# Five of sixteen products of a selective scan made in the turned layout, and the sum over states opened on TensorE

## The diff under test

Five steps of a group (2, 5, 8, 11, 14) make du x B in the turned layout, with positions on the partitions, where B is one number per partition for each block of 128 positions. TensorE turns the du tile once per group, in eight blocks of 128 x 128, through the PSUM tile of the spread B; ScalarE copies it to SBUF. For each of the five steps ScalarE multiplies the eight blocks by their column of B, and TensorE turns the eight products back into the PSUM tile that held the decay; the decay of those steps goes to an SBUF tile. GpSimd keeps three products with B (1, 7, 12), VectorE eight. The columns of B are turned in the branch stage. The turned tiles lie in the space of the gate, which is stored to DRAM in the branch stage and loaded in the output stage. TensorE opens the sum of a group with the skip term (a diagonal matrix) or with the y of the other direction, and ScalarE copies the sum out.

```diff
+    ON_TURN = (2, 5, 8, 11, 14)
+        du_t = gate[:, 0:T].rearrange("p (j d) -> p j d", d=C)
+        dbu_t = gate[:, T:3 * T].rearrange("p (a j d) -> p a j d", a=2, d=C)
+        da_sb = gate[:, 3 * T:4 * T]
...
 # branch stage, SyncE
+                    for q in range(Q):
+                        sp.wait_ge(st["z_done"], (q + 1) * NCH // Q)
+                        sp.dma_start(gate_kept[:, quarter(q)], gate[:, quarter(q)]).then_inc(st["gate_stored"], 16)
 # branch stage, VectorE
+                    def columns(q):
+                        dve.wait_ge(st["bc_turned"], q + 1)
+                        rows = turned_ps(q).rearrange("p j (c n) -> p j c n", n=2 * N)
+                        dve.tensor_copy(b_cols[:, q, :, :, :],
+                                        rows[:, :, :, ON_TURN[0]:ON_TURN[-1] + 1:ON_TURN[1] - ON_TURN[0]])\
+                           .then_inc(st["cols"], 1)
 # branch stage, TensorE
+                    def turn_group(q):
+                        pe.wait_ge(st["kept"], q + 1)
+                        if q >= 2:
+                            pe.wait_ge(st["cols"], q - 1)
+                        for j in range(T // C):
+                            last = pe.matmul(turned_ps(q)[:, j, :], cs[:, q % 2, j * C:(j + 1) * C], ident[:, :],
+                                             start=True, stop=True, is_transpose=True)
+                        last.then_inc(st["bc_turned"], 1)
...
 # scan stage
-            ON_POOL = (2, 5, 8, 11, 14)
+            ON_POOL = (1, 7, 12)
+            T_AT = 13.5
+            LEAD = 3
+            def decay_of(s):
+                return da_sb if on_turn(s) else flat(da_ps[s % 2])
 # scan stage, TensorE
+                    def turn_du(g):
+                        pe.wait_ge(st["du_done"], g + 1)
+                        for j in range(T // C):
+                            last = pe.matmul(b_ps[:, j // 4, j % 4 * C:(j % 4 + 1) * C],
+                                             du[:, g % 2, j * C:(j + 1) * C], ident[:, :],
+                                             start=True, stop=True, is_transpose=True)
+                        last.then_inc(st["du_turned"], 1)
+
+                    def turn_back(s):
+                        pe.wait_ge(st["dbu_t_done"], 2 * turn_until[s])
+                        if s >= 2:
+                            pe.wait_ge(st["scan_done"], s - 1)
+                        for j in range(T // C):
+                            last = pe.matmul(da_ps[s % 2][:, j // 4, j % 4 * C:(j % 4 + 1) * C],
+                                             dbu_t_of(s)[:, j, :], ident[:, :],
+                                             start=True, stop=True, is_transpose=True)
+                        last.then_inc(st["dbu_back"], 1)
+
+                    def begin_y(g):
+                        k = pieces[g][0]
+                        if g >= 1:
+                            pe.wait_ge(st["y_kept"], g)
+                        for j in range(2):
+                            if k < 2:
+                                pe.matmul(y_ps[:, j, :], ds_diag[:, k, :], src(g, j * BANK, BANK),
+                                          start=True, stop=False)
+                            else:
+                                pe.matmul(y_ps[:, j, :], ident[:, :], kept_y(g)[:, half_of(j)],
+                                          start=True, stop=False)
...
                     for s in range(S + LAG):
+                        if s + 1 < S and on_turn(s + 1):
+                            turn_back(s + 1)
                         for at in turns_between(s + 1, s + 2):
                             take(at)
                         if s >= LAG:
...
 # scan stage, ScalarE
+                    def keep_y(g):
+                        act.wait_ge(st["y_done"], N * (g + 1))
+                        act.activation(kept_y(g), flat(y_ps), ACT.Copy).then_inc(st["y_kept"], 1)
+
+                    def keep_du_t(g):
+                        act.wait_ge(st["du_turned"], g + 1)
+                        act.wait_ge(st["dbu_t_done"], 2 * TURNED * g)
+                        act.activation(du_t.rearrange("p j d -> p (j d)"), flat(b_ps), ACT.Copy)\
+                           .then_inc(st["du_t_kept"], 1)
+
+                    def times_b_t(s, half):
+                        if half == 0:
+                            act.wait_ge(st["du_t_kept"], s // N + 1)
+                            if turn_until[s] > 2:
+                                act.wait_ge(st["dbu_back"], turn_until[s] - 2)
+                        for j in range(4 * half, 4 * half + 4):
+                            last = act.activation(dbu_t_of(s)[:, j, :], du_t[:, j, :], ACT.Identity, scale=b_col(s, j))
+                        last.then_inc(st["dbu_t_done"], 1)
...
                     for s in range(S):
                         g, n = s // N, s % N
                         if s + 1 < S:
                             decay(s + 1)
                         if s >= 1:
                             carry_on(s - 1)
+                        if n == KEEP_AT and g >= 1:
+                            keep_y(g - 1)
+                        if s + LEAD - 1 < S and on_turn(s + LEAD - 1):
+                            times_b_t(s + LEAD - 1, 1)
                         for at in turns_between(s + 1, s + 2):
                             take(at)
+                        if s + LEAD < S and on_turn(s + LEAD):
+                            times_b_t(s + LEAD, 0)
...
 # scan stage, VectorE
-                        if n == KEEP_AT and g >= 1:
-                            keep_y(g - 1)
...
 # output stage, SyncE
+                    for q in range(QUARTERS):
+                        sp.dma_start(gate[:, quarter(q)], gate_kept[:, quarter(q)]).then_inc(st[f"gate_{q}"], 16)
```

More of the change, by code:

```diff
@@ L197, in layer0 @@
     PE_TAPS = 4
+    ON_TURN = (2, 5, 8, 11, 14)
+    TURNED = len(ON_TURN)
     normed = nc.dram_tensor("normed", [D, L], F32).ap()
@@ L202, in layer0 @@
     bc_rows = nc.dram_tensor("bc_rows", [DIRS * C, T], F32).ap()
+    gate_kept = nc.dram_tensor("gate_kept", [C, L], F32).ap()
     with ExitStack() as ctx:
@@ L214, in layer0 @@
         avg128 = sb("avg128", [C, C])
-        select = sb("select", [6 * N, 2 * N, C], BF16)
+        select = sb("select", [6 * N, N, C], BF16)
         taps = sb("taps", [C, 9])
@@ L227, in layer0 @@
         ds_sum = sb("ds_sum", [C, 2])
+        ds_diag = sb("ds_diag", [C, 2, C])
         a_neg = sb("a_neg", [C, DIRS * N])
@@ L243, in layer0 @@
         prod = sb("prod", [C, PROD_BUFS, T])
+        b_cols = sb("b_cols", [C, DIRS, PIECES * 2, 4, TURNED])
         carry = sb("carry", [C, N])
@@ L280, in window @@
             return pad[:, i * ROWS + dy:i * ROWS + dy + ROWS, dx:dx + W]
-        st = Stage(nc, "l0w", ["loaded", "prep", "comb"])
+        st = Stage(nc, "l0w", ["loaded", "prep", "comb", "ds_summed"])
         loads = [(ident, A["ident"]), (gavg, A["gavg"]), (centre64, A["centre64"]), (avg64, A["avg64"]),
@@ L318, in _ @@
                     dve.tensor_tensor(cv_w[:, m, :], in_x[:, :], cv_taps[:, m * C:(m + 1) * C], ALU.mult)
-                dve.tensor_copy(select[:, :, :].rearrange("p a b -> p (a b)"), ut[0:6 * N, :])
-                dve.tensor_tensor(ds_sum[:, :], ds[:, 0:2], ds[:, 2:4], ALU.add)
+                dve.tensor_copy(select[:, :, :].rearrange("p a b -> p (a b)"), ut[0:6 * N, 0:N * C])
+                dve.tensor_tensor(ds_sum[:, :], ds[:, 0:2], ds[:, 2:4], ALU.add).then_inc(st["ds_summed"], 1)
+                dve.wait_ge(st["ds_summed"], 1)
+                for k in range(2):
+                    dve.tensor_scalar(ds_diag[:, k, :], ident[:, :], ds_sum[:, k:k + 1], None, ALU.mult)
                 dve.wait_ge(st["comb"], 1)
@@ L425, in branch_stage @@
                                    "bc", "hi", "rest", "mid", "lo", "kept", "kept_stored_0", "kept_stored_1",
+                                   "gate_stored", "bc_turned", "cols",
                                    "hi_stored_0", "mid_stored_0", "lo_stored_0",
@@ L440, in group_flat, with turned_ps @@
                 return group_ps(q).rearrange("p a t -> p (a t)")
+            def turned_ps(q):
+                first = 2 + q % 2 * 2
+                return banks[:, first:first + 2, :].rearrange("p a (j r) -> p (a j) r", r=C)
             with nc.Block() as block:
@@ L454, in _ @@
                         sp.wait_ge(done, 16 * GROUPS // 2)
+                    sp.wait_ge(st["gate_stored"], 16 * Q)
                 @block.gpsimd
@@ L503, in _ @@
                     rest(1)
+                    columns(0)
                     rest(2)
                     low(1)
+                    columns(1)
                     rest(3)
                     low(2)
+                    columns(2)
+                    columns(3)
                     low(3)
@@ L547, in _ @@
                         group(q)
+                        turn_group(q - 1)
+                    turn_group(GROUPS - 1)
                 @block.scalar
@@ L575, in keep @@
```

(77 more changed lines are left out.)

13 lines of the change are left out of this document (2 added, 11 removed).

## The computation

```python
xs = jnp.stack([x1, x2, x1[:, :, ::-1], x2[:, :, ::-1]], axis=1)   # rows, columns, both backwards
x_dbl = jnp.einsum('bkdl,kcd->bkcl', xs, x_proj_w)
dts, Bsx, Csx = jnp.split(x_dbl, [R, R + N], axis=2)               # N = 16 states
delta = jax.nn.softplus(jnp.einsum('bkrl,kdr->bkdl', dts, dt_w) + dt_b[None, :, :, None])
A = -jnp.exp(A_logs).reshape(K, DI, N)                             # K = 4 directions, DI = 128
...
def step(h, inp):
    u_t, d_t, B_t, C_t = inp
    dA = jnp.exp(d_t[..., None] * A)
    h = dA * h + (d_t * u_t)[..., None] * B_t[:, :, None, :]
    return (h, jnp.einsum('bkdn,bkn->bkd', h, C_t))
_, ys = lax.scan(step, h0, (uT, dT, BT, CT))
return jnp.moveaxis(ys, 0, -1) + Dp[None, :, :, None] * u          # the skip term
...
y = out_y[:, 0] + inv_y[:, 0] + wh_y + invwh_y                     # the four directions are added
y = layer_norm(y, on_g, on_b) * jax.nn.silu(z)
```

## Baseline

| | before |
|---|---|
| median of three runs | 12838.01 us |
| the profiled execution's own time | 12825.34 us |
| its span | 12823.8 us |
| PE busy | 9550.1 us (74%) |
| DVE busy | 9324.0 us (73%) |
| ACT busy | 4802.6 us (37%) |
| POOL busy | 7833.8 us (61%) |
| mean granted TensorE clock | 0.885 of full speed |

### Its profile

How to read it: one execution, slowest core, us unless ns; L and a number is a source line. 1 busy time by engine, 2 the same in 40 slices (tenths; PEclk the granted TensorE clock), 3 DMA queues, 4 the chain that set the end, 5 groups by cost and what they waited for, 6 DMA issues and landing times. The chain is left out here.

```text
span 12823.8 us, 110083 instructions
## 1 busy us (share of the span) xinstructions
PE 9550.1 (74%) x34792; PEld 4417.7 (34%) x34792; DVE 9324.0 (73%) x6998; ACT 4802.6 (37%) x6992; POOL 7833.8 (61%) x3988
## 2 busy tenths in 40 slices
PE   6777776677677677767677777767788888886997
PEld 2222222223222222222222222222233333336997
DVE  6996997799699699699869969975565757572112
ACT  3443443444444344344334434445533334340000
POOL 3995994799599299589749959940063736360000
PEclk8898998888888789888888989888888989898998
DMA  3663663555455266466536636630132322221001
GB/s 125 203 204 138 204 206 123 182 204 194 146 206 203 97 205 206 136 206 204 176 123 206 207 136 205 204 107 26 34 96 79 90 82 86 82 78 41 2 1 54
DMA packets 547044, 1765.58 MB, mean 138 GB/s; under 512 B 76048, under 2 KB 113904, under 8 KB 545016
## 3 DMA queue, kind: packets, MB, share of 16 engines
q1 hardware_dynamic: 491096, 1606.51, 36.9%
q0 software_dynamic: 55296, 151.07, 4.0%
HBM read 1659.55 MB, written 97.53 MB: 137 GB/s over the span
## 5 line engine op out<-in xcount | busy, mean ns | idle before, releaser
L886 POOL TENSOR_TENSOR s_prod<-s_hs,s_cs 128x1024 f32<-128x1024 f32 x2048 | 4903.2, 2416 | 392.6 <-PE p_banks L729 337.9
L729 PE MATMUL p_banks<-s_prod,s_ident 128*128 128x512 f32 x8192 | 4243.0, 656 | 151.4 <-DVE s_pad_t L835 34.4
L776 ACT ACTIVATE p_banks<-s_work,s_a_neg 128x1024 f32<-128x1024 f32 x2048 | 2288.4, 1118 | 3695.1 <-DVE s_hs L858 3680.0
L858 DVE TENSOR_TENSOR_SCAN s_hs<-p_banks,s_carry,s_dbu 128x1024 f32<-128x1024 f32 x1056 | 2434.4, 2334 | 0.4
L729 PEld LDWEIGHTS p_banks<-s_prod,s_ident 128*128 128x128 f32 x8192 | 1735.6, 213 | 2022.6 <-issue 1739.8
L1569 POOL DMA_INDIRECT s_corners<-corner_table,s_index x1152 | 1202.7, 1044 | 1830.9 <-issue 1658.9
L698 PE MATMUL p_banks<-s_split,s_select 96*128 96x512 bf16 x2816 | 944.1, 420 | 1757.9 <-DVE s_dbu L823 1738.5
L878 POOL TENSOR_TENSOR s_dbu_pool<-s_dbu_pool,s_work 128x1024 f32<-128x1024 f32 x640 | 1507.9, 2356 | 766.4 <-DVE s_work L839 766.4
L823 DVE TENSOR_TENSOR s_dbu<-s_work,p_banks 128x1024 f32<-128x1024 f32 x1408 | 1685.5, 1197 | 36.5 <-PE p_banks L698 23.2
L858 DVE TENSOR_TENSOR_SCAN s_hs<-p_banks,s_carry,s_dbu_pool 128x1024 f32<-128x1024 f32 x480 | 1124.5, 2343 | 81.2 <-POOL s_dbu_pool L878 71.7
L698 PEld LDWEIGHTS p_banks<-s_split,s_select 96*128 96x128 bf16 x2816 | 217.0, 100 | 2773.0 <-DVE s_dbu L823 2441.3
(11 more groups left out here) (242 smaller groups left out, 9624.7 us busy)
## 6 DMA issues: line engine op xcount, KB each, us to landing
s_cs<-bc_rows SPq DMA_DIRECT2D x2048, 512.0 KB, 4.1
s_dbu_pool<-bc_rows SPq DMA_DIRECT2D x640, 512.0 KB, 5.1
s_split<-bc_parts SPq DMA_DIRECT2D x384, 64.0 KB, 3.6
s_x<-x_after_layer SPq DMA_DIRECT2D x48, 512.0 KB, 6.0
s_corners<-corner_table,s_index POOLq DMA_INDIRECT x1152
corner_table<-s_corners SPq DMA_DIRECT2D x8, 2178.0 KB
s_u<-x SPq DMA_DIRECT2D x32, 512.0 KB, 6.1
bc_rows<-s_cs SPq DMA_DIRECT2D x32, 512.0 KB, 3.0
```

Of the source, the lines that this page charges most:

```text
L729: last = pe.matmul(y_ps[:, j, :], ident[:, :], prod[:, s % PROD_BUFS, half_of(j)], start=(n == 0), stop=(n == N - 1))
L776: act.activation(flat(da_ps[s % 2]), delta[:, g % 2, :], ACT.Exp, scale=a_neg[:, k * N + n:k * N + n + 1]).then_inc(st["da_done"], 1)
L858: dve.tensor_tensor_scan(ordered(hs[:, s % 3, :], g), ordered(flat(da_ps[s % 2]), g), ordered(dbu_of(s), g), 0.0 if first else carry[:, n: ...
L886: pool.tensor_tensor(prod[:, s % PROD_BUFS, :], hs[:, s % 3, :], cs[:, s % C_BUFS, :], ALU.mult)\
```

## Forecast, written ahead of the run

VectorE and GpSimd together were taken to bound the scan groups, at 95%. 3.5 us less per group, 128 groups, gave 450 us; other stages added 50: 12838 - 450 + 50 = 12440 us, 12240 to 12720 eight times in ten.

## Measured

The kernel now needs 0.59% more time.

The changed kernel takes 12908.97 us (median of five runs, 12902.71 to 12925.0), against 12838.01 us before. The ratio is 1.0059, with a 95% interval of 1.0048 to 1.007: 71 us slower, where 398 us faster was forecast. The profiled execution has a span of 12907.3 us at a mean granted TensorE clock of 0.912 (0.885 before).

What follows compares the result with a forecast made beforehand.

Steps and rivals of the forecast that it cites:

- the opening of the sum: In each group's sum on TensorE: opening it was to cost 2.0 us more work.
- The work left on VectorE and GpSimd: Per scan group: fewer products with B, and no sum copy on VectorE, were to leave each engine 47.3 us.
- ScalarE at 37 us: Per scan group: 40 short products, 11 us at 0.27 us each, and two full copies were to bring ScalarE to about 37 us.
- TensorE at 47 to 50 us: Per scan group: six turns at 1.8 us and the sum's opening, less three spreads, gave 50.1 us, perhaps 47 at a higher clock.
- The waits: In each scan group: turns back wait for earlier scans and VectorE's next spread queues behind, putting the group at 51.1 us.
- The branch and output stages: Outside the scan: turning B rows, storing and loading the gate were to cost 6 us each time, 50 us in all.
- The way to the other side: TensorE's queue: turns back behind earlier sums, 3.7 us at low clock, make 55.3 us a group, 12980 us; slower 0.09.

## Looking back

### Why the prediction was wrong

The prediction: VectorE and GpSimd, busy 52 us each of 54.6 us per group of 16 scan steps, would both fall to 47.3 us; TensorE would rise to 47 to 50 us; waits behind the turns back would add 3.8 us; a group would take 51.1 us and, with 50 us for other stages, the kernel 12440 us. It took 12908.97 us, 71 us more than the 12838.01 us before.

**The main cause is one wait in TensorE's queue, which the prediction left out.** Once per group TensorE turns the tile du = delta x u, and its queue reaches that turn 5.4 us before GpSimd has made du. Nothing behind it can go: not the spread of B for step 15, for which VectorE then stands 4.5 to 6.2 us per group, and not the sums, for which GpSimd stands. With the turn of a tile that was ready (delta, which makes the result another one) in the same place, at the same work, the kernel took 12518.1 us, 391 us less. With the whole computation kept and the turn merely two places later in the order, it took 12639.14 us, 270 us less. The Trainium skill states the rule behind it ("TensorE: Matmul & The Clock Gate", part 2, "Step-by-step: what each phase is for"): weight loads may be pulled ahead, the matmuls themselves stay in program order. The trace agrees: a sum, a turn back and a spread stood behind the turn that waited for GpSimd, 5.4 us on average per group.

**The second cause is the opening of the sum.** The forecast counted it as 2.0 us of TensorE's work and as no wait. The first sum of a group now needs a copy by ScalarE, then four more matmul passes. GpSimd fills its product buffers, is late with its own product with B for step 7, and VectorE's scan waits 3.1 us for it. With the sum opened and taken out as before, the kernel took 12823.38 us, 86 us less; with delta turned as well, the same edit gave 125 us. Beside the du turn two places later it gave nothing: 12653.97 us, against 12639.14 us without it. It is not bad in itself: in the kernel before, with nothing turned, this part alone took 12787.84 us against 12834.79 us measured beside it, 47 us less.

**The two together are as large as the missing gain.** With delta turned and the sum as before, the kernel took 12392.61 us, 436 us below the kernel before measured beside it (12828.68 us), against a forecast of 398 us below. Its group takes 51.1 us, the forecast's figure, but that is partly luck: VectorE still takes the sum out there, which the forecast had removed, and several terms below were off both ways. That kernel also turns delta and not du. With the whole computation kept the best run is the 12639.14 us of the later turn, half of the forecast gain; whether the rest can be had isn't shown.

Step by step:

- The work left on VectorE and GpSimd, forecast at 47.3 us each per group: 46.4 and 47.6 us. Right within 1 us, with some luck. VectorE's sum that makes delta took 1.41 us instead of 2.58, which the forecast didn't have. On GpSimd two shifts cancelled: the mean product with C fell from 2.42 to 2.36 us (1 us per group), and the mean product with B rose from 2.36 to 2.69 us (1 us per group).
- ScalarE at 37 us: 36.5 us. A product of 128 columns took 0.387 us from start to end, not 0.27, but they overlap: four in a row took 1.26 us. ScalarE was not the bound.
- TensorE at 47 to 50 us: 42.7 us. Mis-sized: a turn back of eight blocks took 1.04 us, not 1.8. Eight turned blocks leave eight records in the trace, one pass each, while the two matmuls of a sum leave four, and the 2,268 matmuls of the last layer 4,536. The sums also got cheaper with the higher clock, a pass 0.608 us on average instead of 0.645. The Trainium skill ("TensorE: Matmul & The Clock Gate", part 4 on PE-mode transpose) gives about 275 ns for a 128 x 128 block in bf16, in one kernel's context; the rows here show 281 ns for each in f32, and eight overlapped in 1.04 us.
- The waits, forecast at 3.8 us per group and put on the turns back and the spread behind them: this step failed. It had no term for the turn of du waiting for GpSimd, and none for the late opening of the sum. VectorE's waits in the window were 88.7 us, of which none for a turn back is in the view. They are 5.8 us per group for the spread, most of it held up by the turn of du, and 3.2 us for GpSimd, 9.0 in all.
- The balance: VectorE had waited 2.5 us per group before. The change took 5.7 us of work from it and added 6.5 us of waits, so a group went from 54.6 to 55.3 us.
- The branch and output stages, forecast at 50 us in all: 1.7 us more between the first two scan stages, and only about 2 us more in all, up to the end of the last scan stage.
- The way to the other side was named as TensorE's one queue, with the low clock and five late turns back, at 55.3 us a group. The queue was right, and 55.3 us is what a group took, but the match of the number is luck. The turn that was late is the sixth, that of du, and it waited for its input and not behind sums; the mean granted clock was 0.96 in the window, higher than the 0.92 before.

What the prediction lacked was a question put to each new instruction: not how long it runs, but when its input is there, counted in the order of the engine that makes it. The kernel before had a sign of it: GpSimd was busy 95% of the time and makes du as one item in that order. In one group its trace shows VectorE done with delta at 1411.97 and GpSimd done with du only at 1416.49 (the lines stand at the end).

### What to carry to other kernels

When work moves to an engine with idle time, list for each new instruction what it waits for and what stands behind it in the same queue. Here one instruction that waited 5.4 us for a busy engine stopped all matmuls behind it, and among them were those that this same engine needed. An edit of its place in the order, or another input that is ready, is a cheap test before the idea is given up. A part that gains alone can cost beside another, as the opening of the sum did (47 us gained alone, 86 us lost beside the turned products): test parts alone and together.

### What the runs showed of the hardware

The wait for du also slowed what came behind it. These are windows of the changed kernel over the time that TensorE stood still, over the du turn behind it, and over the turn back that follows (from : to, us, then the busy us of PE, PEld, DVE, ACT and POOL, the granted clock, DMA share and GB/s):

```profile
1427.30:1432.60 5.30, 0.00 (x0) 0.00 (x0) 5.30 (x4) 2.41 (x6) 5.30 (x4) 0.95 0.31 115
1432.70:1434.50 1.80, 1.80 (x9) 1.80 (x10) 0.88 (x1) 0.00 (x0) 1.80 (x1) 0.50 0.13 48
...
1436.50:1438.00 1.50, 1.50 (x12) 1.15 (x11) 0.00 (x0) 1.43 (x4) 0.98 (x1) 1.00 0.66 205
```

TensorE did nothing for 5.3 us, and in the 1.8 us behind that the granted clock was 0.50, the level of 1.2 GHz; the turn of eight blocks took 1.94 us (its blocks 0.424 us each, on average over the ten turns of the scan window). At 1.00 (2.4 GHz), where the turn back ran, the same eight blocks took 1.04 us. The next sum took 2.44 us in place of 1.88. That is some 1.5 us per group on top of the 5.4 us. With the du turn two places later, where it hardly waited, its blocks took 0.275 us each.

VectorE's sum of two tiles in SBUF, which makes delta (L813 before, L963 after), took 2.58 us on average before and 1.41 us after, the same operation on the same size. A product of GpSimd that began while it ran took 3.33 us, not 2.36; the kernel before has one such product per group too, one with C. The Trainium skill ("GPSIMD Engine Reference", section 1, "Specifications") says that GpSimd shares its SBUF interfaces with VectorE and names two SBUF inputs as a case of contention; the rows agree that the two slow each other. In both meetings below the later of two overlapping instructions is the longer one: before, VectorE's sum begins 0.37 us into a product and takes 3.07 us; after, it begins when a product is nearly over and takes 1.36 us. In both, GpSimd's next product pays about 1 us.

The sum in the window of the kernel before:

```profile
L813 DVE SCALAR_TENSOR_TENSOR s_work<-s_work 128x1024 f32<-128x1024 f32 x11 | 28.4, 2583 | 0.0
```

In that of the changed kernel:

```profile
L963 DVE SCALAR_TENSOR_TENSOR s_work<-s_work 128x1024 f32<-128x1024 f32 x10 | 14.1, 1405 | 0.0
```

One meeting in the kernel before, in order of time. The two products take 5.65 us together, and GpSimd's making of du (L870) follows:

```profile
1408.53 5.65 POOL L886 TENSOR_TENSOR s_prod<-s_hs,s_cs 128x1024 f32<-128x1024 f32 x2
...
1408.90 3.07 DVE L813 SCALAR_TENSOR_TENSOR s_work<-s_work 128x1024 f32<-128x1024 f32 x1
...
1414.14 2.35 POOL L870 TENSOR_TENSOR s_work<-s_work,s_u 128x1024 f32<-128x1024 f32 x1
```

And one in the changed kernel, where the product ahead of these began at 1422.26 and took 2.36 us:

```profile
1424.35 1.36 DVE L963 SCALAR_TENSOR_TENSOR s_work<-s_work 128x1024 f32<-128x1024 f32 x1
...
1424.59 3.33 POOL L1016 TENSOR_TENSOR s_dbu_pool<-s_dbu_pool,s_work 128x1024 f32<-128x1024 f32 x1
```
